# Layered graph network on one core: preparations that turn a tile ahead, joints moved aside, six spare products

## The chip, the cores and the metric

The kernel runs on one core of a Trainium2 chip. The metric is the device time of one execution in microseconds (us). Five engines with queues of their own work side by side: TensorE (PE, with its weight loads as PEld), VectorE (DVE), ScalarE (ACT), GpSimd (POOL, which here only issues indirect DMAs) and SyncE (SP, which only issues DMAs). They meet in semaphores. TensorE's clock has two levels, 1.2 and 2.4 GHz; the profile gives the granted clock as a share of the upper.

## The reference

Four layers over 4096 nodes with 128 features; each adds its result to `x`, and each reads the adjacency matrix (4096 x 4096, zeros and ones).

```python
# in front of every layer
h = jnp.maximum(_layernorm(x, axis=-1), 0.0)
# layer 0: attention over neighbours, 4 heads; then layer norm and relu
pair = Wlh[:, None] + Wrh[None]; e = einsum(leaky_relu(pair, 0.2), a); alpha = softmax(where(adj, e, -1e9))
# layer 1: scores h W_k h' + b_k chosen by adj == k, leaky relu, softmax, alpha @ h
e = jnp.einsum('knd,md->knm', hw, hidden) + b[:, None, None]
# layer 2: 4 heads of 32 features
Wx = (x @ W).reshape(N, H, OUT_F)
e = jax.nn.leaky_relu(e_src[:, None, :] + e_dst[None, :, :], 0.2)
alpha = jax.nn.softmax(jnp.where((adj == 0)[:, :, None], -jnp.inf, e), axis=1)
out = jnp.einsum('ijh,jhf->ihf', alpha, Wx)
# layer 3
return x + jnp.matmul(adj.astype(x.dtype), x)
```

## The kernel before

The nodes stand in 32 tiles of 128 rows. `xs` holds x, `rows` the rows that a layer multiplies, `cols` the same turned (features by nodes). Every engine has its own program, written out in order; loops are hardware loops over pairs of tiles, with the first and last pair often peeled. Nothing but this order and the semaphores decides what runs when.

**Preparation** (`prep_vector`, `prep_scalar`, `prep_tensor`, numbered by layer). VectorE makes the statistics of all 32 tiles (`row_stats_vector`: `bn_stats` a tile, then 32 `bn_aggr`, then a root on ScalarE). Then ScalarE normalises a tile into `hrow` (L346), TensorE transposes it into `prep_T` (L403), ScalarE copies it out (L365 into `hcol`, L367 or L369 into `cols`), and in layers 0 and 2 TensorE multiplies `hcol` with the weights into `prep_W` (L409, L412) before it transposes the next tile. In layer 0 ScalarE copies `prep_W` to `kvs` and SyncE stores it with three DMAs a tile (L1610, L1612); in layer 2 VectorE copies it to `rows` and `si` (L328, L329); in layer 1 ScalarE copies `hrow` to `rows` as well (L350).

**Layer 0** gathers the neighbours' rows with one indirect DMA per slot (L754), in an order of the nodes by degree. For tiles 0 to 7 that order is found during the preparation: VectorE counts degrees, SyncE sends the keys to memory and back (`ranks_sync`, L814, L816, in its queue behind tile 16's stores), VectorE ranks them (L553), TensorE does eight small products (L697, behind 12 pairs of tiles), GpSimd gathers tile 0's adjacency rows, VectorE makes its list, and the ring gathers start.

**Layer 1** per tile: scores of 512 columns (L1185), masks and softmax on VectorE and ScalarE, then the tail.

**The tail** (`tail_tensor`, `tail_evac`, `turn`) serves layers 1 and 2. A tile's probabilities, 128 x 4096, are transposed in 8 groups of 4 blocks (L1010, four groups ahead), ScalarE copies each group from PSUM to `pT_ring` (L1042), and TensorE multiplies the four blocks with `rows` (L1046 with 128 columns in layer 1, L1454 with 32 in layer 2). A product of float32 stands in the trace as two instructions, a transpose as one.

**Layer 2** begins with 32 products of 512 columns (L1443) that spread the destination scores over all partitions into `dbc`, copied by VectorE (even ones, L1313) and ScalarE (odd ones, L1395). Then per tile and head: ScalarE adds the source score (L1400; for head 3 VectorE, L1326), VectorE does the leaky relu (L1331) and adds the mask with a maximum (L1341), ScalarE takes the exponential (L1411) into `P2[h % 2]`, and the tail follows. In ScalarE's order an exponential stands between the two halves of a head's copies, and a sum for the next tile behind the second half, except in head 0. `P2` is `[cols, P2b]`: head 0's exponential may not be written before all spreading products have read `cols`.

**The joint** from layer 1 to 2: after the last tile SyncE loads layer 2's weights, VectorE makes sums and copies of them (`l2_weights_vector`) and then all statistics.

Of the kernel before, what the change touches and what calls it, by code (L numbers as in the profile page):

```python
# [6 lines left out]
F32 = mybir.dt.float32  # L7
# [13 lines left out]
BEHIND = 2  # L21
PART = 32
# [6 lines left out]
RANKS_AFTER = 12  # L29
# [83 lines left out]
def build(nc, x_in, adj, W_l, W_r, W_v, a0, ln_g, ln_b, W1, b1, W2, a2, out):  # L113
# [5 lines left out]
    with ExitStack() as ctx:  # L119
# [30 lines left out]
        brow = sb("brow", [P, D])  # L150

# [3 lines left out]
        def layer_sems(n, names):  # L155
# [5 lines left out]
                                + " w_ready w_out" * (n in (0, 2)) + " arow" * (n == 0)) for n in range(4)]  # L161
# [93 lines left out]
        w2s = sb("w2s", [P, D + HEADS], F32, z2)  # L255
        asd = sb("asd", [P, HEADS, 2, HD], F32, z2)
        wa = sb("wa", [P, D], F32, z2)
        wd = sb("wd", [P, HEADS], F32, z2)
        wrep = sb("wrep", [P, HEADS, P], F32, z2)
# [40 lines left out]
        def row_stats_vector(v, src, turn_no):  # L300

            own = (2 * T + 1) * turn_no
            with v.Fori(0, T // 4) as u:
                for k in range(4):
                    v.bn_stats(bst[:, 4 * u + k, :], src[:, 4 * u + k, :]).then_inc(stat_own, 1)
            v.wait_ge(stat_own, own + T)
# [14 lines left out]
        def prep_vector(v, n):  # L321

            q = prep_sems[n]

            def weights(u, p):
                t = 2 * u + p
                v.wait_ge(q["w_ready"], t + 1)
                v.tensor_copy(rows[:, t, :], pW[p][:, 0:D])  # L328
                v.tensor_copy(si[:, t, :], pW[p][:, D:D + HEADS]).then_inc(q["w_out"], 1)  # L329

            row_stats_vector(v, xs, STATS[n])
            if n == 2:
                weights(0, 0)
                weights(0, 1)
                with v.Fori(1, T // 2) as u:
                    weights(u, 0)
                    weights(u, 1)

        def prep_scalar(a, n):
# [3 lines left out]
            def normed(t, p):  # L343
                if not below(t, 2) and n < 3:
                    a.wait_ge(q["hT_ready"], t - 1)
                a.activation(rows[:, t, :] if n == 3 else hrow[p][:, :], xs[:, t, :], ACT.Relu,  # L346
                             bias=nmr[:, bass.ds(t, 1)], scale=rstd[:, bass.ds(t, 1)]).then_inc(q["hrow_ready"], 1)
                if n == 1:
                    a.wait_ge(q["hrow_ready"], t + 1)
                    a.copy(rows[:, t, :], hrow[p][:, :])  # L350
# [9 lines left out]
            def turned(t, p):  # L360
                a.wait_ge(q["hT_ready"], t + 1)
                if n in (0, 2):
# [3 lines left out]
                    if n == 2:  # L366
                        a.copy(cols[:, bass.ts(t, P)], pT[p][:, :])  # L367
                else:
                    a.copy(cols[:, bass.ts(t, P)], pT[p][:, :]).then_inc(q["hcol_ready"], 1)  # L369

            def two(u, last=False):

                for p in range(2):
# [3 lines left out]
                    if n < 3:  # L377
# [16 lines left out]
        def prep_tensor(e, n, between=None):  # L394
            q = prep_sems[n]

            def two(u):
                for p in range(2):
                    t = 2 * u + p
                    e.wait_ge(q["hrow_ready"], t + 1)  # L400
                    if not below(t, 2):
                        e.wait_ge(q["hcol_ready"], t - 1)
                    e.transpose(pT[p][:, :], hrow[p][:, :], ident[:, :]).then_inc(q["hT_ready"], 1)  # L403
                    if n in (0, 2):
                        e.wait_ge(q["hcol_ready"], t + 1)
                        if not below(t, 2):
                            e.wait_ge(q["w_out"], t - 1)
                        if n == 0:
                            e.matmul(pW[p][:, 0:D + KV], hcol[p][:, :], wall[:, :], start=True, stop=True)\  # L409
                             .then_inc(q["w_ready"], 1)  # L410
                        else:
                            e.matmul(pW[p][:, 0:D + HEADS], hcol[p][:, :], w2s[:, :], start=True, stop=True)\  # L412
                             .then_inc(q["w_ready"], 1)
            two(0)
            if between is None:
                with e.Fori(1, T // 2) as u:
# [1342 lines left out]
```

## Time and profile before

| | |
|---|---|
| median of 3 runs | 5508.32 us (5507.03 to 5509.13) |
| the profiled execution | 5507.86 us, span 5506.1 us |
| TensorE busy | 4772.0 us, 87% |
| VectorE busy | 2926.8 us, 53% |
| ScalarE busy | 2474.3 us, 45% |
| GpSimd busy | 1250.6 us, 23%, all of it in layer 0 |
| layer 0 | to about 1850 us |
| layer 1 with its preparation | about 1902 to 2596 us |
| layer 2 with its preparation | about 2596 to 5226 us |
| layer 3 | to the end |

Times in the trace count from the start of the span. A stage is read in two steps: the windows tell how busy each engine is there and which clock TensorE was granted, and the timelines tell the order and what ended an engine's idle time. A busy TensorE says nothing of its pace: the same instruction takes twice as long at the lower level.

### The profile page before, as it was taken

The page shows a single profiled execution, that of the slowest core. Times are in us where ns is not written, and L with a number is a line of the kernel's source. Part 1 is how long each engine was busy: PE and PEld are TensorE (multiplying, and loading weights), DVE is VectorE, ACT ScalarE, POOL GpSimd, SP SyncE. Part 2 cuts the span into 40 slices and gives each one's busy share as a digit, 9 for nine tenths or more (in the row PEclk, how much of TensorE's full clock was granted, in tenths as well). Part 3 has the DMA queues.
Part 4 walks back from the last instruction along what each step waited for, and adds up shares of the span by engine and source line. Part 5 has one row for each costly group of instructions (what it writes and reads, how often), then busy time and mean ns, then how long its engine had stood idle before and what let it go on. Part 6 is the DMA issues. An engine that isn't in the chain of part 4 may idle for free.

```text
span 5506.1 us, 64893 instructions
## 1 busy us (share of the span) xinstructions
PE 4772.0 (87%) x24354; PEld 4079.3 (74%) x24354; DVE 2926.8 (53%) x4758; ACT 2474.3 (45%) x2836; POOL 1250.6 (23%) x1341
## 2 busy tenths in 40 slices
PE   3677777777777479997799999999999999999979
PEld 1455555555555246666599999999999999999956
DVE  6357446456465446665554555455545554555354
ACT  2243042032011167775555555555555555555455
POOL 0777677677777200000000000000000000000000
PEclk6778787787788689999555555555555555555589
DMA  6565565465544312221000000000000000000076
GB/s 237 143 210 176 136 221 185 124 222 178 128 145 133 99 73 107 107 107 62 31 16 31 30 30 15 30 30 30 17 29 30 30 18 27 30 30 15 1 260 244
DMA packets 103419, 519.08 MB, mean 94 GB/s; under 512 B 26960, under 2 KB 40272, under 8 KB 82800
## 3 DMA queue, kind: packets, MB, share of 16 engines
q0 software_dynamic: 65088, 233.39, 14.6%
q1 hardware_dynamic: 38192, 283.87, 14.2%
q8 instruction: 82, 1.34, 0.1%
q14 instruction: 57, 0.47, 0.0%
HBM read 506.40 MB, written 10.77 MB: 94 GB/s over the span
## 4 chain that ended last, share of the span: by engine, by line
PE 66%; POOL 11%; DVE 10%; issue 6%; DMA 3%; ACT 2%; SPq 0%; DVEq 0%; ACTq 0%; POOLq 0%
PE pO L1454 29%; PE pX L1010 19%; POOL ring L754 10%; PE pS L1185 4%; PE pO L1046 4%; PE pO L1569 3%; DVE cand L442 2%; DVE ring L496 2%; PE pE L690 1%; DMA ring<-kv_rows,idx 1%; PE pK L682 1%; DVE key L435 1%; PE pK L685 1%; DVE top L458 1%; PE pXb L1558 1%
## 5 line engine op out<-in xcount | busy, mean ns | idle before, releaser
L1454 PEld LDWEIGHTS pO<-rows,pT_ring 128*128 128x128 f32 x8192 | 1873.8, 334 | 0.9 <-ACT pT_ring L1042 0.9
L1454 PE MATMUL pO<-rows,pT_ring 128*128 128x32 f32 x8192 | 1796.8, 384 | 0.5 <-ACT pT_ring L1042 0.5
L1042 ACT COPY pT_ring<-pX 128x512 f32<-128x512 f32 x1280 | 736.8, 584 | 1207.1 <-PE pX L1010 1188.5
L754 POOL DMA_INDIRECT ring<-kv_rows,idx x1216 | 1153.2, 948 | 384.0 <-issue 365.2
L1331 DVE SCALAR_TENSOR_TENSOR Z<-Z 128x4096 f32<-128x4096 f32 x128 | 566.5, 4425 | 1090.8 <-ACT Z L1400 1089.7
L643 ACT ACTIVATE kl<-pK 128x1024 f32<-128x1024 f32 (+3 forms) x168 | 157.2, 939 | 1151.2 <-PE pK L685 1151.2
L682 PE MATMUL pK<-ident,lrow 128*128 128x512 f32 (+1 forms) x624 | 401.6, 731 | 274.4 <-DMA ring<-kv_rows,idx 274.3
L1341 DVE CUSTOM_DVE_ANT_0 Z<-Z,mask 128x4096 f32<-128x4096 f32 x128 | 566.5, 4426 | 26.0 <-DVE Z L1331 26.0
L1010 PE MATMUL pX<-ident,cols 128*128 128x128 f32 x2048 | 559.8, 429 | 17.6 <-ACT cols L1411 17.6
L1010 PE MATMUL pX<-ident,P2b 128*128 128x128 f32 x2048 | 560.5, 429 | 0.0
L685 PEld LDWEIGHTS pK<-ident,ring 128*128 128x128 f32 x2432 | 382.9, 224 | 188.9 <-issue 187.9
L1010 PEld LDWEIGHTS pX<-ident,cols 128*128 128x128 f32 x2048 | 462.2, 263 | 18.4 <-ACT cols L1411 18.4
L1010 PEld LDWEIGHTS pX<-ident,P2b 128*128 128x128 f32 x2048 | 462.5, 263 | 0.0
L729 PE MATMUL pA<-ring,ident 128*128 128x512 f32 (+1 forms) x624 | 339.0, 708 | 103.0 <-DVE ring L496 103.0
L481 DVE TENSOR_TENSOR E<-pE,ring 128x112 f32<-128x112 f32 (+8 forms) x44 | 10.9, 270 | 740.9 <-PE pE L690 740.9
L685 PE MATMUL pK<-ident,ring 128*128 128x128 f32 x2432 | 377.2, 306 | 0.0
L1400 ACT ACTIVATE Z<-dbc,si 128x4096 f32<-128x4096 f32 x96 | 356.2, 3711 | 0.1
L729 PEld LDWEIGHTS pA<-ring,ident 128*128 128x128 f32 x624 | 143.6, 236 | 279.8 <-issue 262.7
L690 PE MATMUL pE<-ablk,kl 128*128 128x4 f32 x2432 | 300.9, 257 | 40.2 <-ACT kl L643 40.2
L690 PEld LDWEIGHTS pE<-ablk,kl 128*128 128x128 f32 x2432 | 303.1, 203 | 41.8 <-ACT kl L643 41.8
L682 PEld LDWEIGHTS pK<-ident,lrow 128*128 128x128 f32 x624 | 117.9, 231 | 291.6 <-DMA ring<-kv_rows,idx 253.4
L1185 PE MATMUL pS<-cols,hs 128*128 128x512 f32 x512 | 248.1, 623 | 37.2 <-ACT hs L1142 32.5
(173 smaller groups left out, 4781.6 us busy)
## 6 DMA issues: line engine op xcount, KB each, us to landing
adj<-in_adj_dram SPq DMA_DIRECT2D x96, 2048.0 KB, 8.1
pre_adj<-in_adj_dram SPq DMA_DIRECT2D x25, 2048.0 KB, 8.9
ring<-kv_rows,idx POOLq DMA_INDIRECT x1216, 2.8
first_adj<-in_adj_dram SPq DMA_DIRECT2D x4, 2048.0 KB, 16.9
adj_tile<-in_adj_dram SPq DMA_DIRECT2D x3, 2048.0 KB, 17.1
kv_rows<-kvs SPq DMA_DIRECT2D x64, 65.0 KB, 2.1
l_rows<-kvs SPq DMA_DIRECT2D x32, 64.0 KB, 1.9
rkeys<-rank_keys SPq DMA_DIRECT2D x4, 512.0 KB, 4.3
```

The costliest lines, as they stand in the source:

```text
L682: e.matmul(bank[:, b:b + m, :], left, ident[:, :].unsqueeze(1).to_broadcast([P, m, P]), start=True, stop=False)
L685: ins = e.matmul(bank[:, k, :], rows_in[:, k, 0:D], ident[:, :], start=False, stop=(k == b + m - 1))
L690: ins = e.matmul(scores_out[:, k, :], turned[:, k, :], ablk[:, :], start=True, stop=True)
L729: ins = e.matmul(pA[:, 0:m, :], ident[:, :], ring[:, at + k:at + k + m, D:2 * D], start=(k0 + k == 0), stop=(k0 + k + m == CAPS[r]))
L754: g.indirect_dma_start(out=out, out_offset=None, in_=rows_of, in_offset=bass.IndirectOffsetOnAxis(ap=index, axis=0))\
L1010: ins = e.transpose(pX[g % 4][:, k * P:(k + 1) * P], pbuf[:, j * P:(j + 1) * P], ident[:, :])
L1042: a.copy(pT_ring[:, at:at + 512], pX[g % 4][:, :]).then_inc(L["evac"], 1)
L1185: e.matmul(pS[c % 2][:, :], hs[p][:, :], cols[:, c * 512:(c + 1) * 512], start=True, stop=True)\
L1331: v.scalar_tensor_tensor(Z2[p][:, :], Z2[p][:, :], SLOPE, Z2[p][:, :], ALU.mult, ALU.max)\
L1341: v.tensor_tensor_reduce(Z2[p][:, :], Z2[p][:, :], mask2[:, :], 1.0, -3e38, ALU.add, ALU.max, zm2[p][:, :]).then_inc(L2["zmax"], 1)
L1400: a.activation(Z2[h % 2][:, :], dbc[:, h, :], ACT.Identity, bias=si[:, t, h:h + 1])\
L1454: lambda j, pT: e.matmul(pO[p][:, f], pT, rows[:, j, f], start=(j == 0), stop=(j == T - 1)), h == HEADS - 1)
```

## The change

Seven edits, all of order:

1. `prep_tensor` transposes tile t + 1 ahead of multiplying tile t, in all preparations.
2. Layer 0: the rank keys are sent behind tile 24's stores (`RANKS_SENT`), not tile 16's, and the ranking products stand behind 14 pairs of tiles, not 12.
3. Layer 1's preparation: VectorE does both copies (to `rows` and `cols`), ScalarE only normalises.
4. Layer 2's preparation: VectorE copies `prep_T` to `hcol` and, a tile later, `prep_W` to `rows` and `si`; ScalarE copies `hcol` to `cols`.
5. Layer 2's weights are loaded with layer 1's and made ahead of layer 1's masks; its statistics are made tile by tile inside layer 1 (`stats`), and only the aggregation follows the last tile.
6. Layer 2's start: head by head. Heads 0 and 1 are copied by both engines, head 2 by ScalarE, head 3 by VectorE; a head's sum starts when its part of `dbc` stands. `P2` is `[P2b, cols]`.
7. In layer 2's first tile, ahead of head 1's tail, TensorE does six products of 512 columns (`WARM`) whose result nobody reads.

```diff
-RANKS_AFTER = 12
+RANKS_AFTER = 14
+RANKS_SENT = 24
...
+            def kept_rows(t, p):
+                v.wait_ge(q["hrow_ready"], t + 1)
+                v.tensor_copy(rows[:, t, :], hrow[p][:, :]).then_inc(q["kept"], 1)
+                v.wait_ge(q["hT_ready"], t + 1)
+                v.tensor_copy(cols[:, bass.ts(t, P)], pT[p][:, :]).then_inc(q["hcol_ready"], 1)
...
+            def turned_and_weighed(t, p):
+                v.wait_ge(q["hT_ready"], t + 1)
+                if not below(t, 2):
+                    v.wait_ge(q["w_ready"], t - 1)
+                    v.wait_ge(q["kept"], t - 1)
+                v.tensor_copy(hcol[p][:, :], pT[p][:, :]).then_inc(q["hcol_ready"], 1)
+                if not below(t, 1):
+                    weights(t - 1, 1 - p)
...
             def turned(t, p):
-                a.wait_ge(q["hT_ready"], t + 1)
-                if n in (0, 2):
+                if n == 0:
+                    a.wait_ge(q["hT_ready"], t + 1)
                     if not below(t, 2):
                         a.wait_ge(q["w_ready"], t - 1)
                     a.copy(hcol[p][:, :], pT[p][:, :]).then_inc(q["hcol_ready"], 1)
-                    if n == 2:
-                        a.copy(cols[:, bass.ts(t, P)], pT[p][:, :])
                 else:
-                    a.copy(cols[:, bass.ts(t, P)], pT[p][:, :]).then_inc(q["hcol_ready"], 1)
+                    a.wait_ge(q["hcol_ready"], t + 1)
+                    a.copy(cols[:, bass.ts(t, P)], hcol[p][:, :]).then_inc(q["kept"], 1)
...
-                    if n < 3:
+                    if n in (0, 2):
                         turned(t, p)
...
                 for p in range(2):
                     t = 2 * u + p
-                    e.wait_ge(q["hrow_ready"], t + 1)
-                    if not below(t, 2):
-                        e.wait_ge(q["hcol_ready"], t - 1)
-                    e.transpose(pT[p][:, :], hrow[p][:, :], ident[:, :]).then_inc(q["hT_ready"], 1)
+                    if not (last and p == 1):
+                        turned(t + 1, 1 - p)
                     if n in (0, 2):
-                        e.wait_ge(q["hcol_ready"], t + 1)
-                        if not below(t, 2):
-                            e.wait_ge(q["w_out"], t - 1)
-                        if n == 0:
-                            e.matmul(pW[p][:, 0:D + KV], hcol[p][:, :], wall[:, :], start=True, stop=True)\
-                             .then_inc(q["w_ready"], 1)
-                        else:
-                            e.matmul(pW[p][:, 0:D + HEADS], hcol[p][:, :], w2s[:, :], start=True, stop=True)\
-                             .then_inc(q["w_ready"], 1)
+                        weighed(t, p)
...
+            def stats(t):
+
+                v.wait_ge(L1["o_read"], t + 1)
+                v.bn_stats(bst[:, t, :], xs[:, t, :]).then_inc(stat_own, 1)
...
-            pairs(v, tile)
-            v.wait_ge(L1["o_read"], T)
+            peeled_pairs(v, tile)
+            stats(T - 1)
+            row_scales_vector(v, STATS[2])
...
-        P2 = [cols, P2b]
+        P2 = [P2b, cols]
...
+        def by_scalar(k):
+
+            return k % 2 == 1 if k < 2 * GROUPS else k < 3 * GROUPS
...
+            spread(0)
             mask(0)
-            for h in range(2):
-                leaky(0, h)
-                masked(0, h)
+            spread(1)
+            leaky(0, 0)
+            masked(0, 0)
+            spread(3)
+            leaky(0, 1)
+            masked(0, 1)
...
+            for h in range(2):
+                spread(h)
+                a.wait_ge(L2["d_outV"], GROUPS // 2 * (h + 1))
+                a.wait_ge(L2["d_outA"], GROUPS // 2 * (h + 1))
+                sums(0, h)
+            spread(2)
+            exps(0, 0, 0)
...
-                    e.wait_ge(L2["d_outA" if k % 2 else "d_outV"], (k - 4) // 2 + 1)
+                    e.wait_ge(L2["d_outA" if by_scalar(k - 4) else "d_outV"], copied_upto(k - 4))
...
+                    if below(t, 1) and h == 1:
+                        for k in range(WARM):
+                            e.matmul(pS[k % 2][:, :], ident[:, :], rows[:, 0:4, :].rearrange("p t d -> p (t d)"),
+                                     start=True, stop=True)
...
-                if t == T // 2:
+                if t == RANKS_SENT:
                     ranks_sync(y, 0)
```

TensorE from layer 2's preparation on (`prep_T` the turned tile, `prep_W` the multiplied one, `pX` the spread scores or turned probabilities). Before:

```order
L403 MATMUL prep_T<-ident,hrow 128x128 [waits L2prep_hrow_ready,L2_wmade]
L412 MATMUL prep_W<-w2s,hcol 128x132 [waits L2prep_hcol_ready]
L403 MATMUL prep_T<-ident,hrow 128x128 [waits L2prep_hrow_ready]
...
L1443 MATMUL pX<-cols,wrep 128x512 [waits L2prep_w_out]
L1443 MATMUL pX<-cols,wrep 128x512 x3
L1443 MATMUL pX<-cols,wrep 128x512 [waits L2_d_outV]
L1443 MATMUL pX<-cols,wrep 128x512 [waits L2_d_outA]
...
L1443 MATMUL pX<-cols,wrep 128x512 [waits L2_d_outA]
L1010 MATMUL pX<-ident,cols 128x128 [waits L2_p_ready]
```

After:

```order
L428 MATMUL prep_T<-ident,hrow 128x128 [waits L2prep_hrow_ready,L2_wmade]
L428 MATMUL prep_T<-ident,hrow 128x128 [waits L2prep_hrow_ready]
L438 MATMUL prep_W<-w2s,hcol 128x132 [waits L2prep_hcol_ready]
L428 MATMUL prep_T<-ident,hrow 128x128 [waits L2prep_hcol_ready,L2prep_hrow_ready]
L438 MATMUL prep_W<-w2s,hcol 128x132 [waits L2prep_hcol_ready]
...
L438 MATMUL prep_W<-w2s,hcol 128x132 [waits L2prep_w_out,L2prep_hcol_ready] x2
L1509 MATMUL pX<-cols,wrep 128x512 [waits L2prep_w_out]
L1509 MATMUL pX<-cols,wrep 128x512 x3
...
L1509 MATMUL pX<-cols,wrep 128x512 [waits L2_d_outA] x9
L1509 MATMUL pX<-cols,wrep 128x512 [waits L2_d_outV] x4
L1047 MATMUL pX<-ident,P2b 128x128 [waits L2_p_ready,L2_d_outA,L2_d_outV]
```

In the preparation the transpose of the next tile now stands ahead of each product with `w2s`. The spreading products stand as before, but the last four wait for VectorE (`L2_d_outV`) and those before them for ScalarE (`L2_d_outA`), and the first transposes read `P2b`.

TensorE where head 0 of tile 0 ends and head 1 begins (`pT_ring` the turned blocks), after the change:

```order
L1524 MATMUL pO<-rows,pT_ring 128x32 [waits L2_evac]
L1524 MATMUL pO<-rows,pT_ring 128x32 x3
L1047 MATMUL pX<-ident,cols 128x128 x4
L1521 MATMUL pS<-rows,ident 128x512 x6
L1524 MATMUL pO<-rows,pT_ring 128x32 [waits L2_evac]
L1524 MATMUL pO<-rows,pT_ring 128x32 x3
L1047 MATMUL pX<-ident,cols 128x128 x4
```

The six products stand between the last transposes made ahead and head 1's first product, and wait for nothing of their own. Before there was nothing between these.

VectorE at layer 2's start (`dbc` the spread scores, `Z_0` and `Z_1` the scores of heads 0 and 1). Before:

```order
L1313 COPY dbc<-pX 128x512 [waits L2_d_ready] x16
L1318 TENSOR_SCALAR mask<-adj 128x4096 [waits L2_adj]
L1331 SCALAR_TENSOR_TENSOR Z_0<-Z_0 128x4096 [waits L2_z_in]
L1341 ISA Z_0,zm_0<-Z_0,mask 128x4096 [waits L2_mask,L2_own]
L1341 ISA zm_0 128x1
L1344 TENSOR_SCALAR nm_0<-zm_0 128x1 [waits L2_zmax]
```

After:

```order
L1369 COPY dbc<-pX 128x512 [waits L2_d_ready] x4
L1374 TENSOR_SCALAR mask<-adj 128x4096 [waits L2_adj]
L1369 COPY dbc<-pX 128x512 [waits L2_d_ready] x4
L1387 SCALAR_TENSOR_TENSOR Z_0<-Z_0 128x4096 [waits L2_z_in]
L1397 ISA Z_0,zm_0<-Z_0,mask 128x4096 [waits L2_mask,L2_own]
L1397 ISA zm_0 128x1
L1400 TENSOR_SCALAR nm_0<-zm_0 128x1 [waits L2_zmax]
L1369 COPY dbc<-pX 128x512 [waits L2_d_ready] x8
L1387 SCALAR_TENSOR_TENSOR Z_1<-Z_1 128x4096 [waits L2_z_in]
```

The 16 copies are now three blocks of 4, 4 and 8, and head 0's two passes stand ahead of the last eight.

SyncE in layer 0's preparation, after the change, behind tile 24's stores:

```order
L1682 DMA kv_rows<-kvs 64x260 [waits L0prep_w_out]
L1682 DMA kv_rows<-kvs 64x260
L1684 DMA l_rows<-kvs 128x128
L851 DMA rank_keys<-rkey 128x8 [waits L0_rkey]
L853 DMA rkeys<-rank_keys 128x1024 [waits L0_rkey_out]
L1682 DMA kv_rows<-kvs 64x260 [waits L0prep_w_out]
L1682 DMA kv_rows<-kvs 64x260
```

The key's two DMAs stood behind tile 16's stores before, eight tiles earlier in the queue.

## Rows read from the trace of the kernel before

**Rows 1.** Windows: stretch, its length, busy us of each engine, granted clock.

```profile
228.90:231.30 2.40, 2.40 (x25) 2.40 (x23) 0.00 (x0) 2.10 (x2) 1.79 (x3) 1.00 0.42 111
231.40:233.60 2.20, 2.20 (x11) 2.12 (x11) 0.00 (x0) 0.10 (x1) 1.60 (x2) 0.50 0.46 121
...
1980.00:1984.00 4.00, 3.02 (x12) 2.15 (x11) 3.97 (x4) 2.18 (x5) 0.00 (x0) 0.70 0.00 0
2020.00:2024.00 4.00, 2.93 (x14) 1.47 (x13) 2.81 (x2) 1.86 (x4) 0.00 (x0) 1.00 0.02 8
2725.00:5222.00 2497.00, 2497.00 (x12216) 2497.00 (x12214) 1293.84 (x660) 1374.17 (x1363) 0.00 (x0) 0.50 0.07 25
```

Engines stand as PE, PEld, DVE, ACT, POOL; behind the clock the share of the DMA engines and GB/s.

**Rows 2.** Timeline of TensorE: start, length, line, operation, count, idle before.

```profile
228.98 4.63 PE L690 MATMUL pE<-ablk,kl 128*128 128x4 f32 x32
...
1978.39 3.67 PE L1010 MATMUL pX<-ident,P 128*128 128x128 f32 x16 [5.89 <-ACT P L1160]
...
2557.02 1.06 PE L1046 MATMUL pO<-rows,pT_ring 128*128 128x128 f32 x8
...
2558.35 1.06 PE L1046 MATMUL pO<-rows,pT_ring 128*128 128x128 f32 x8
...
2617.06 0.45 PE L403 MATMUL prep_T<-ident,hrow 128*128 128x128 f32 x1 [20.99 <-ACT hrow L346]
...
2663.02 30.44 PE L1443 MATMUL pX<-cols,wrep 128*128 128x512 f32 x64 [0.56 <-DVE si L329]
2711.03 3.68 PE L1010 MATMUL pX<-ident,cols 128*128 128x128 f32 x16 [17.57 <-ACT cols L1411]
...
2725.22 1.75 PE L1454 MATMUL pO<-rows,pT_ring 128*128 128x32 f32 x8
...
2727.68 1.75 PE L1454 MATMUL pO<-rows,pT_ring 128*128 128x32 f32 x8
```

**Rows 3.** Timeline of VectorE in layer 2.

```profile
2707.06 4.42 DVE L1331 SCALAR_TENSOR_TENSOR Z<-Z 128x4096 f32<-128x4096 f32 x1
...
2716.21 4.41 DVE L1331 SCALAR_TENSOR_TENSOR Z<-Z 128x4096 f32<-128x4096 f32 x1
...
3034.11 2.35 DVE L1326 TENSOR_SCALAR Z<-dbc,si 128x4096 f32<-128x4096 f32 x1 [0.78 <-ACT P2b L1411]
...
3045.71 2.29 DVE L1318 TENSOR_SCALAR mask<-adj 128x4096 bf16<-128x4096 int32 x1
```

**Rows 4.** Timeline of ScalarE: copies, sum passes, an exponential.

```profile
2579.55 2.02 ACT L1042 COPY pT_ring<-pX 128x512 f32<-128x512 f32 x4
...
2694.17 7.31 ACT L1400 ACTIVATE Z<-dbc,si 128x4096 f32<-128x4096 f32 x2
...
3010.53 3.71 ACT L1411 ACTIVATE cols<-Z,nm 128x4096 f32<-128x4096 f32 x1
```

**Rows 5.** Timeline of SyncE's queue and of GpSimd in layer 0's preparation.

```profile
66.70 1.11 SPq L1610 DMA_DIRECT2D kv_rows<-kvs  x2
...
68.48 1.11 SPq L1610 DMA_DIRECT2D kv_rows<-kvs  x2
...
83.40 0.45 SPq L814 DMA_DIRECT2D rank_keys<-rkey  x1
...
137.20 0.99 POOL L776 DMA_INDIRECT agg_rows<-outb,perm  x1 [7.25 <-DVE tsum L472]
```

**Rows 6.** Timeline of TensorE in layer 1's preparation, first and last of 32.

```profile
1916.21 0.47 PE L403 MATMUL prep_T<-ident,hrow 128*128 128x128 f32 x1 [51.15 <-ACT hrow L346]
...
1948.83 0.48 PE L403 MATMUL prep_T<-ident,hrow 128*128 128x128 f32 x1 [0.41 <-ACT hrow L346]
```

**Rows 7.** Timeline of VectorE from layer 1's end into layer 2's preparation.

```profile
2596.19 0.35 DVE L1119 SCALAR_TENSOR_TENSOR xs<-pO,ri,xs 128x128 f32<-128x128 f32 x1 [8.71 <-PE pO L1046]
...
2613.08 2.22 DVE L308 BATCH_NORM_AGGREGATE mv<-bst 128x2 f32<-128x6 f32 x32
...
2618.71 0.29 DVE L328 COPY rows<-prep_W 128x128 f32<-128x128 f32 x1 [2.32 <-PE prep_W L412]
```

More of the change, by code:

```diff
@@ L21 @@
 BEHIND = 2
+WARM = 6
 PART = 32
@@ L160, in build @@
         prep_sems = [layer_sems(f"{n}prep", "hrow_ready" + " hT_ready hcol_ready" * (n < 3)
[L161 removed]
+                                + " kept" * (n in (1, 2)) + " w_ready w_out" * (n in (0, 2)) + " arow" * (n == 0)) for n in range(4)]
         layer_done = [sem(f"layer_done{n}") for n in range(3)]
@@ L345, in normed @@
                     a.wait_ge(q["hT_ready"], t - 1)
+                if not below(t, 2) and n == 1:
+                    a.wait_ge(q["kept"], t - 1)
                 a.activation(rows[:, t, :] if n == 3 else hrow[p][:, :], xs[:, t, :], ACT.Relu,
                              bias=nmr[:, bass.ds(t, 1)], scale=rstd[:, bass.ds(t, 1)]).then_inc(q["hrow_ready"], 1)
-                if n == 1:
-                    a.wait_ge(q["hrow_ready"], t + 1)
-                    a.copy(rows[:, t, :], hrow[p][:, :])
             def weighed(u, p):
@@ L421, in prep_tensor @@
                 between()
-                with e.Fori(RANKS_AFTER, T // 2) as u:
+                with e.Fori(RANKS_AFTER, T // 2 - 1) as u:
                     two(u)
+            two(T // 2 - 1, True)
         def settled(eng):
@@ L1127, in tile @@
                     mask(u + 1, p)
+                if not below(t, 1):
+                    stats(t - 1)
                 finish(u, p)
@@ L1290, in l2_sync, with copied_upto @@
                 y.dma_start(adj2[:, :], adj_tile(t)).then_inc(L2["adj"], 16)
+        def by_scalar(k):
+            return k % 2 == 1 if k < 2 * GROUPS else k < 3 * GROUPS
+        def copied_upto(k):
+            return sum(by_scalar(i) == by_scalar(k) for i in range(k + 1))
         def l2_weights_vector(v):
@@ L1309, in l2_vector, with spread @@
         def l2_vector(v):
-            for k in range(HEADS * GROUPS):
-                if k % 2 == 0:
+            def spread(h):
+                for k in range(GROUPS * h, GROUPS * (h + 1)):
+                    if by_scalar(k):
+                        continue
                     v.wait_ge(L2["d_ready"], k + 1)
-                    v.tensor_copy(dbc[:, k // GROUPS, (k % GROUPS) * 512:(k % GROUPS + 1) * 512], pX[k % 4][:, :])\
+                    v.tensor_copy(dbc[:, h, (k % GROUPS) * 512:(k % GROUPS + 1) * 512], pX[k % 4][:, :])\
                      .then_inc(L2["d_outV"], 1)
@@ L1391, in l2_scalar, with spread @@
         def l2_scalar(a):
-            for k in range(HEADS * GROUPS):
-                if k % 2 == 1:
+            def spread(h):
+                for k in range(GROUPS * h, GROUPS * (h + 1)):
+                    if not by_scalar(k):
+                        continue
                     a.wait_ge(L2["d_ready"], k + 1)
-                    a.copy(dbc[:, k // GROUPS, (k % GROUPS) * 512:(k % GROUPS + 1) * 512], pX[k % 4][:, :])\
+                    a.copy(dbc[:, h, (k % GROUPS) * 512:(k % GROUPS + 1) * 512], pX[k % 4][:, :])\
                      .then_inc(L2["d_outA"], 1)
```

77 lines of the change are left out of this document (51 added, 26 removed).

## The prediction, made before the changed kernel ran

> **What bounds the kernel now.** I read the windows by stage first, then the timelines of TensorE, ScalarE and VectorE in layer 2, then the joints. Layer 2 is the largest stage: in its stretch of 2497 us TensorE is busy all the time and its granted clock is 0.50, the lower level, 1.2 GHz [rows 1]. A group there (8 product instructions of 32 columns, 4 transposes) takes 2727.68 - 2725.22 = 2.46 us [rows 2], a head of 8 groups 19.6 us, 32 tiles of 4 heads 2512 us. In layer 1 the same group, with 128 columns, takes 2558.35 - 2557.02 = 1.33 us [rows 2] at a clock of 1.00, 2.4 GHz. ScalarE and VectorE are busy for 55% and 52% of layer 2 [rows 1], so they wait for TensorE. The question that outweighs all others is whether layer 2 can run at the upper level. The clock falls just before it: the spreading products end at about 2693.5, TensorE waits 17.57 us for the first exponentials, and starts at 1.2 GHz [rows 2]. Nothing after that raises it, though TensorE never pauses.
>
> **The spare products, and what layer 2 costs at 2.4 GHz.** The change puts 6 products of 512 columns (12 instructions) behind head 0. The 64 instructions of that shape in the spreading took 30.44 us, 0.48 us each with the first few at the lower level [rows 2]; so 12 cost 5.7 us, and at twice the time 11.4. I take 8: they start at 1.2 GHz, and a stretch like the start of that row comes first. In that row such a stream raised the clock, so I expect a rise here. From then on a group costs at least half of 2.46, 1.23 us, and at most the 1.33 of layer 1 with its wider products; I take 1.27, a head 10.2 us for TensorE alone. Now the other two matter. VectorE: from one head to the next 2716.21 - 2707.06 = 9.15 us, and per tile 2.35 us for head 3's sum, 2.29 for the mask and about 1 for finishing [rows 3]: (36.6 + 5.6) / 4 = 10.6 us a head. ScalarE: 4 copies in 2.02 us, 3.71 us for an exponential, 3.6 for a sum pass (7.31 for two) [rows 4]; 8 copies, one exponential and three quarters of a sum make 10.4 us. All three are near each other, and they don't overlap freely: TensorE has four groups copied ahead, and while ScalarE is away for a pass it eats them up. Half a head then takes 1.9 + 3.7 = 5.6 us against TensorE's 5.1, so TensorE waits some 0.5 us; one half in eight has no pass. Per head: (7 x 5.6 + 5.1) / 4 = 11.1 us. 127 heads at 11.1 in place of 19.6 give 1080 us. The bounds: 10.6 a head (VectorE never waits) 1143 us, 12.0 (a little more waiting) 965 us.
>
> **Does the clock stay up?** No row shows 32-column products at 2.4 GHz, so I bound by neighbours. For it: layer 1 keeps 1.00 over 2020 to 2024 although TensorE is busy 2.93 us of 4 [rows 1], a longer pause than 0.5 us; and the 32-column groups at 1.2 GHz are one steady mix that neither raises the clock nor had one to lose. Against it: in layer 0, 32 products of 4 columns without a pause began at 1.00 and the clock was 0.50 by 231.40 [rows 1, 2]. Products that stream few columns can lose the clock with no wait at all. Layer 2's mix lies between: two thirds of its time goes to short products, the rest to transposes of 128 columns.
>
> What transposes do is told by one row: after a pause of 5.89 us TensorE did 16 transposes and nothing else from 1978.39 on, in 3.67 us, 0.23 us each, which is the lower level's pace [rows 2], and the clock averages 0.70 over 1980 to 1984 [rows 1]: it rose when there had been transposes alone. So they feed it, and a third of layer 2's time is such work. I lean to "it stays", at not much better than even, since the pauses of 0.5 us are new and dilute the mix.
>
> The Trainium skill ("TensorE: Matmul & The Clock Gate", Part 4) says that transpose mode does not count as activity of the engine for its clock. By that rule layer 2 would fall back at once, and the time would be the first rival's; the row at 1978.39 speaks against it. The same page's last table says that the clock holds as long as no long idle gap separates bursts. By that the forecast stands; the row of layer 0 shows a fall without any gap, so I do not rest on it.
>
> **Layer 0's preparation.** The rank keys go out behind tile 24's stores in place of tile 16's. One tile's three stores take 68.48 - 66.70 = 1.78 us on SyncE's queue; the row at 66.70 is tile 9. At that pace tile 24 is through at 66.70 + 16 x 1.78 = 95.2, against 83.40 now [rows 5]: 12 us later. Behind the keys hang the ranking on VectorE, the permuted adjacency row, the list of tile 0 and the first ring gathers on GpSimd at 137.20, which waited for that list [rows 5]. Turning a tile ahead spares TensorE's wait for the copy, but that end of the preparation is not what comes last. The gathers then run issue after issue, so I let the delay through: +12 us. Bounds: 0, if slack in the later groups absorbs it, and +19, if the stores keep the present mean pace of (83.40 - 66.70) / 8 = 2.1 us and more.
>
> **Layer 1's preparation.** 32 tiles take 1948.83 - 1916.21 = 32.6 us [rows 6], 1.05 a tile, by ScalarE's normalising and two copies. Both copies go to VectorE: two of about 0.29 us [rows 7], plus a wait each. I take 0.72 a tile: -10 us (0 to -16). The weights for layer 2 and the masks now come behind it on VectorE; its next work there is the first scores, tens of microseconds later, so they cost nothing.
>
> **The joint.** Now VectorE's last update is at 2596.19, statistics over all tiles are aggregated from 2613.08 and TensorE starts at 2617.06 [rows 7, 2]. The loading and making of weights and 32 statistics lie between. They move into layer 1, where VectorE has room. What is left is one statistic (0.3), and the 2617.06 - 2613.08 = 4.0 us chain: about 4.8 us in place of 20.9. -16 us, and I see no reason for less than 14.
>
> **Layer 2's preparation.** 2617.06 to about 2663: 46 us, 1.43 a tile, a chain of transpose, ScalarE copy, product. Turned a tile ahead, the busiest engine is VectorE with two copies of 0.29 [rows 7], a very small one and waits: 0.9 us a tile. -17 us (-8 to -22).
>
> **Layer 2's start.** From the first spreading product at 2663.02 to the first transpose at 2711.03 it takes 48 us [rows 2]: 30 for products, then sums, VectorE's two passes (9.2 us) and an exponential in line. The new order starts the sum of head 0 after 8 products and puts VectorE's passes beside the rest. By my schedule: 10 us to the first sum, 8 to the second half's copies, 9.2 for VectorE, 5.5 for its eight copies of head 3: 33 to 36 us. -13 us (-5 to -16).
>
> **The sum**, against the profiled execution's 5507.9 (span 5506.1 and 1.8 around it; the median of the runs is 5508.3, the same for this purpose): 5507.9 - 1080 + 8 + 12 - 10 - 16 - 17 - 13 = 4392; as I cannot tell 1.25 from 1.27 us a group, I say **4390 us**, with 4320 to 4510 as this case's own range.
>
> **The rivals.**
> 1. *The clock falls back* within the first heads, as in layer 0's short products. TensorE is again at 19.6 us a head, and as now nothing lifts it. Left are the joints, less a head or two at the fast pace (some 8 us each): 5507.9 + 8 - 8 + 12 - 56 = 5464 us; 5435 to 5495 by the bounds.
> 2. *It falls back later*, at an unlucky meeting of pauses. Every head still to come costs 8.5 us more; halfway that is 4930 us.
> 3. *Slower.* The clock is lost as in 1, and VectorE becomes the chain of the preparations: each of its copies waits for TensorE and ScalarE in turn, so that a tile of layer 1's costs 1.5 us (+13) and of layer 2's 1.9 (+15), and the keys come 19 us late. 5507.9 + 19 + 13 + 15 - 16 - 13 = 5526 us. It decides above about 1.2 and 1.6 us a tile. VectorE's short copies speak against it.
>
> **How the numbers follow.** The forecast 0.55, rival 1 0.35, rival 2 0.05, rival 3 0.03, and 0.02 for joints that give nothing at a lost clock, which is no change. A difference of 0.2%, about 11 us, is what a measurement of this kernel can tell from none. Faster 0.95, same 0.02, slower 0.03. No range that leaves out one of the two large cases holds the time 8 times in 10, so it goes from 4320 to 5495.
>
> **What would show it.** The windows of layer 2: granted clock 1.00 and some 490 product and transpose instructions in 55 us, not in 100, TensorE with pauses of half a microsecond, ScalarE above 90% busy. If the clock is 0.50 there, the time of its fall and what TensorE did before it say which rival it was. The keys' row on SyncE's queue near 95 and the first ring gather near 149 show the price in layer 0; TensorE's first transpose of layer 2's preparation within 5 us of VectorE's last update shows the joint. The forecast is wrong if the spare products do not raise the clock, if the mix cannot hold it, or if ScalarE and VectorE hold each other up beyond 12 us a head.

## The result: 5346.9 us, with layer 2 fast for 170 us and slow for the rest

The changed kernel takes 5346.89 us (median of 4, 5344.1 to 5348.67), the kernel before 5508.47; the ratio is 0.9707 (0.969 to 0.9723). That is 162 us less, where 1118 were forecast. The joints moved nearly as forecast; layer 2 did not. Windows of the changed kernel (columns as in [rows 1]):

```profile
2700.00:2860.00 160.00, 155.98 (x1404) 150.61 (x1403) 141.76 (x73) 149.09 (x156) 0.00 (x0) 1.00 0.15 54
2860.00:2864.00 4.00, 4.00 (x40) 4.00 (x38) 2.41 (x4) 4.00 (x3) 0.00 (x0) 1.00 0.05 8
2864.00:2868.00 4.00, 1.57 (x12) 1.33 (x11) 4.00 (x1) 4.00 (x5) 0.00 (x0) 0.91 0.02 4
2868.00:5080.00 2212.00, 2197.16 (x10729) 2193.04 (x10728) 1145.62 (x614) 1203.71 (x1196) 0.00 (x0) 0.50 0.08 27
```

The clock did rise (its mean over 2696 to 2700 is 0.92), stayed at 1.00 for some 170 us, fell near 2867, and then was 0.50 to the end of the layer. TensorE's timeline of the same kernel shows the rise, at the spare products, and the fall:

```profile
2637.15 13.82 PE L1509 MATMUL pX<-cols,wrep 128*128 128x512 f32 x26 [0.45 <-DVE si L336]
...
2670.78 1.97 PE L1047 MATMUL pX<-ident,P2b 128*128 128x128 f32 x16 [0.79 <-DVE dbc L1369]
...
2691.75 1.75 PE L1524 MATMUL pO<-rows,pT_ring 128*128 128x32 f32 x8
2693.32 1.09 PE L1047 MATMUL pX<-ident,cols 128*128 128x128 f32 x4
2694.20 6.52 PE L1521 MATMUL pS<-rows,ident 128*128 128x512 f32 x12
2700.56 0.97 PE L1524 MATMUL pO<-rows,pT_ring 128*128 128x32 f32 x8
...
2863.62 0.63 PE L1047 MATMUL pX<-ident,P2b 128*128 128x128 f32 x4
2866.69 1.39 PE L1524 MATMUL pO<-rows,pT_ring 128*128 128x32 f32 x8 [2.43 <-ACT pT_ring L1079]
2867.89 1.09 PE L1047 MATMUL pX<-ident,P2b 128*128 128x128 f32 x4
2868.78 1.75 PE L1524 MATMUL pO<-rows,pT_ring 128*128 128x32 f32 x8
```

Eight products of 32 columns take 1.75 us before the spare products and 0.97 behind them. Then TensorE stands still for 2.43 us, and from 2867 on it is at 1.75 again. The row puts the pause down to ScalarE's copy. ScalarE's timeline:

```profile
2863.59 2.21 ACT L1079 COPY pT_ring<-pX 128x512 f32<-128x512 f32 x4
2865.49 3.92 ACT L1473 ACTIVATE cols<-Z,nm 128x4096 f32<-128x4096 f32 x1
```

Product and copy go group by group, so the first of the four copies, begun at 2863.59, would have been enough, and even the last was done by 2865.8, 0.9 us ahead of TensorE's next product. It was something else. What held TensorE is shown by the instructions that its queue carries out itself, among them the jump back at the end of a loop (`COMPARE_BRANCH`). Here are those of the loop's line (L1099, `peeled_pairs`), in layer 2, with minimum, median and maximum duration in ns, and first and last start. The changed kernel, first at this one jump, then at all 13 of that stretch:

```profile
L1099 PEldq COMPARE_BRANCH  x1: 4178/4178/4178, 2862.2 to 2862.2; - x1
L1099 PEldq COMPARE_BRANCH  x13: 3327/3572/4178, 2862.2 to 4750.7; - x13
```

and the kernel before, where the same line is L1062:

```profile
L1062 PEldq COMPARE_BRANCH  x13: 207/208/211, 3025.8 to 4909.9; - x13
```

The jump back of TensorE's loop over two tiles took 0.21 us before and takes 3.3 to 4.2 us now, every lap. The one at 2862.23 ends at 2866.41, and the next product starts at 2866.69: TensorE went on until 2864.25, so it had some 2 us of work queued, and then had nothing to do. The page of the profile tells the same in its list of DMA queues, in a row that one passes over easily. The changed kernel:

```profile
q8 instruction: 199, 3.26, 0.3%
```

and before:

```profile
q8 instruction: 82, 1.34, 0.1%
```

117 packets more, of 16 KB. In one lap at the lower level (3178 to 3335) the changed kernel has 9 of them; in the lap from 3026 to 3183 before there is none. 13 x 9 = 117.

### The profile page after: what moved, and what is told of

It is laid out like the page before. It is cut to its first block, busy times and chain, and to the rows that moved or that the text cites. A ratio compares the mean times of both kernels' runs of the same rounds, so it can differ in the third digit from the quotient of the medians.

```text
span 5346.9 us, 64991 instructions
## 1 busy us (share of the span) xinstructions
PE 4632.9 (87%) x24366; PEld 3934.5 (74%) x24366; DVE 2946.9 (55%) x4854; ACT 2447.0 (46%) x2740; POOL 1252.0 (23%) x1341
## 4 chain that ended last, share of the span: by engine, by line
PE 58%; ACT 3%; issue 2%; DVE 1%; ACTq 0%; DVEq 0%
PE pO L1524 26%; PE pX L1047 17%; PE pS L1233 5%; PE pO L1083 4%; PE pO L1641 3%; PE pXb L1630 1%; ACT pT_ring L1079 1%; ACT Z L1462 1%; PE pX L1509 0%; PE prep_W L438 0%; ACT cols L1473 0%; ACT P2b L1473 0%; ACT hs L1190 0%; PE prep_T L428 0%; DVE Z L1613 0%
## 5 line engine op out<-in xcount | busy, mean ns | idle before, releaser
L1524 PEld LDWEIGHTS pO<-rows,pT_ring 128*128 128x128 f32 x8192 | 1768.2, 317 | 19.9 <-ACT pT_ring L1079 14.6
L1524 PE MATMUL pO<-rows,pT_ring 128*128 128x32 f32 x8192 | 1706.0, 370 | 9.6 <-ACT pT_ring L1079 7.7
L680 ACT ACTIVATE kl<-pK 128x1024 f32<-128x1024 f32 (+3 forms) x168 | 157.4, 940 | 1163.8 <-PE pK L722 1163.8
L1047 PE MATMUL pX<-ident,cols 128*128 128x128 f32 x2048 | 532.7, 412 | 0.0
L1047 PE MATMUL pX<-ident,P2b 128*128 128x128 f32 x2048 | 530.1, 411 | 0.8 <-DVE dbc L1369 0.8
L1047 PEld LDWEIGHTS pX<-ident,cols 128*128 128x128 f32 x2048 | 438.6, 252 | 0.0
L1047 PEld LDWEIGHTS pX<-ident,P2b 128*128 128x128 f32 x2048 | 436.4, 250 | 1.6 <-DVE dbc L1369 1.6
L518 DVE TENSOR_TENSOR E<-pE,ring 128x112 f32<-128x112 f32 (+8 forms) x44 | 10.9, 269 | 744.3 <-PE pE L727 744.3
```

The lines of the kernel that those rows point to most:

```text
L1047: ins = e.transpose(pX[g % 4][:, k * P:(k + 1) * P], pbuf[:, j * P:(j + 1) * P], ident[:, :])
L1524: lambda j, pT: e.matmul(pO[p][:, f], pT, rows[:, j, f], start=(j == 0), stop=(j == T - 1)), h == HEADS - 1)
```

## The theory, and what could stand against it

**Theory A.** Instructions come to TensorE in blocks of 16 KB. The loop of layer 2 does two tiles a lap and is 1611 instructions long (768 weight loads, 768 matmuls and 75 of the queue's own between two jumps of the trace), the same in both kernels. What changed is where it lies. The start of each packet, against the instruction of the loop at which TensorE's queue then stood (worked out from the start times of the loop's register instructions, changed kernel, lap from 3023.6 on):

```
packet 3099.82: between instruction  805 and  830, less 3 x 256:  37 to 62
packet 3127.59: between instruction 1081 and 1106, less 4 x 256:  57 to 82
packet 3151.32: between instruction 1333 and 1358, less 5 x 256:  53 to 78
packet 3175.85: between instruction 1584 and 1609, less 6 x 256:  48 to 73
```

The bounds of all four rows fit if a packet starts every 256 instructions (16 KB are then 64 bytes each) and the first bound lies 57 to 62 instructions into the loop. (The first two of the lap come later, behind the refill at the jump.) So the loop starts at 194 to 199 in a block, ends at 1805 to 1810, and touches 8 blocks of 256, the last with 13 to 18 instructions. In the kernel before, by a count that no trace shows, it starts 63 instructions earlier, at 131 to 136, and touches 7. A run below bears the count out: with 60 instructions put ahead of that loop its packets come 76.2, 103.7, 127.7 and 152.2 us into a lap, those of the changed kernel 76.2, 104.0, 127.7 and 152.2. By the theory 7 blocks all stay in TensorE's buffer; with 8 they don't, the jump waits for a fetch, TensorE runs dry, and the clock falls. Of the 63 instructions the spare products make 24; the rest would be those of the new orders of work.

The Trainium skill ("Runtime: NRT & Kernel Launch", Instruction fetch mechanics) gives 16 KiB blocks of 256 instructions, 128 KiB for TensorE (8 blocks), and a fetch for a jump whose target isn't held; the packets agree with the block, and here a loop that touches 8 of them is not kept. It also says that the target must lie in the current window of 2 pages. The loop before, with 7 blocks and no packet in its laps, shows otherwise.

**Theory B.** The mix of short products loses the clock sooner or later, and the long jump is a coincidence. **Theory C.** There are both.

## The experiments

**Moved, and nothing else.** The input never takes layer 1's branch for other adjacencies. Waits written there are not executed but move all that lies behind them (two waits are taken as one instruction, so 192 as 96; the runs below bear on this too):

```diff
             with e.If(flag(e, 1) > 0):
                 any_tensor(e)
+                for _ in range(192):
+                    e.wait_ge(consts, 4)
             with e.Else():
                 l1_tensor(e)
```

> The changed kernel, with 96 instructions that nobody executes: they stand on TensorE in the branch for non-binary adjacency of layer 1, which this input does not take. What is executed is the same, in the same order; everything of TensorE from layer 1 on lies 96 instructions further in memory. In the changed kernel the profile shows that the jump back of layer 2's loop on TensorE takes 3.3 to 4.2 us in each lap (0.21 us in the kernel before), with 16 KB instruction packets in every lap (none after the first lap before); at the first of them, 2862.23, TensorE stands 2.43 us and the clock goes from 1.00 to 0.50. Theory A (the loop's place in instruction memory: it touches 8 blocks of 256 instructions instead of 7, and no longer stays in TensorE's buffer): jumps back take 0.2 us, no instruction packets in laps 2 and on, no long pause, and the clock stays at 1.00 through layer 2: 5347 - 113 heads x 8.5 us = about 4390 us (4370 to 4420). Theory B (the mix of short products loses the clock anyway, the long jump is a coincidence or an effect): the place changes nothing, 5300 to 5400 us. Theory C: the jump is healed, but the clock falls at another meeting of pauses: between 4450 and 5300 us.

Measured: 4367.77 us (4366.01 to 4370.06), ratio 0.7935 (0.7922 to 0.7948). Its loop's jumps, its windows in layer 2 and its row of instruction packets:

```profile
L1099 PEldq COMPARE_BRANCH  x14: 76/208/215, 2856.4 to 3995.3; - x14
```

```profile
2700.00:2860.00 160.00, 155.83 (x1407) 150.59 (x1405) 143.28 (x72) 153.16 (x158) 0.00 (x0) 1.00 0.14 50
2860.00:2870.00 10.00, 9.75 (x92) 9.52 (x91) 9.69 (x6) 7.74 (x10) 0.00 (x0) 1.00 0.00 0
2870.00:4080.00 1210.00, 1178.55 (x10625) 1140.05 (x10624) 1120.59 (x575) 1141.46 (x1187) 0.00 (x0) 1.00 0.13 45
```

```profile
q8 instruction: 84, 1.38, 0.1%
```

The executed program is the same to the instruction, and 979 us are gone. The clock stays at 1.00 from the spare products to the end of layer 2, so the mix of short products holds it, and Theory B falls. So does C: TensorE's longest pause in 1360 us there is 0.25 us. ScalarE is busy for 94% of that stretch, VectorE for 93%, TensorE for 97%.

**Other distances**: 48, 232 and 248 instructions (96, 464 and 496 waits).

> As the run with 96 unexecuted instructions, with 48. Control for Theory A: by the places where instruction packets start in the changed kernel's trace, its loop begins some 57 to 62 instructions ahead of a block's end; 48 more leave it 9 to 14 ahead of it, and it still touches 8 blocks. Theory A: jumps back of 3 to 4 us in every lap as in the changed kernel, the clock falls at the first, 5330 to 5360 us. If instead any shift heals it (a matter of the jump's own target or of alignment within a block), it gives some 4390 us. Theory B: 5347 us too.

> The same with 232: the loop begins 170 to 175 instructions behind a block's start and ends 6 to 11 instructions ahead of the seventh block's end. Theory A: jumps of 0.2 us, clock 1.00 to the end of layer 2: 4368 us within 10. Rival (further is worse, or the bound lies elsewhere): 5345 to 5385 us. 16 instructions decide over 1000 us if the theory is right.

> The changed kernel with 248 unexecuted instructions, so that layer 2's loop begins some 186 to 191 instructions behind a block's start and runs 5 to 10 instructions into an eighth block. Theory A: long jumps again, the clock falls at the first: 5345 to 5385 us. Rival (any move beyond 62 heals, or only the old place was bad): about 4368 us.

Measured, with the loop's place in its block:

| kernel | starts at | blocks | jump back, median | time (us) |
|---|---|---|---|---|
| changed | 194 to 199 | 8 | 3.57 | 5346.89 |
| + 48 | 242 to 247 | 8 | 3.36 | 5379.63 |
| + 96 | 34 to 39 | 7 | 0.21 | 4367.77 |
| + 232 | 170 to 175 | 7 | 0.21 | 4368.79 |
| + 248 | 186 to 191 | 8 | 3.52 | 5344.75 |

Seven blocks end at 1792, so a loop of 1611 must start at 181 or earlier. Sixteen instructions that nobody executes, from 232 to 248, decide about 976 us. Theory A holds at each. It would not if each wait were an instruction of its own: 96 waits would then put the loop at 34 to 39, and its jumps would be short. With 48 instructions the loop has only 9 to 14 in its first block. TensorE stands 4.59 us at the first jump there and 2.4 to 3.0 us in each later lap, though the clock is low, and a lap takes 159.9 us in place of 157.4: that is the 33 us more. A second fetch, of the block that follows at once behind the jump, would explain it; no run tells the two fetches apart.

**A long jump alone.** The kernel before, with 60 unexecuted instructions (120 waits), and once more for more executions:

> The kernel before, with 60 instructions that nobody executes in the same branch, so that its layer 2 loop touches 8 blocks too (it begins some 120 to 125 instructions ahead of a block's end now). Theory A: jumps back of 3 to 4 us and instruction packets in every lap of layer 2, as in the changed kernel, but the time stays at 5508 us within 10, since at the lower clock four groups of transposes and products (2.45 us each) are queued ahead and TensorE does not run dry; so a place in memory alone costs nothing there. Rival: the long jumps cost about 2 us each, 14 of them 28 us: 5536 us. If the jumps stay at 0.2 us, Theory A is wrong on blocks.

> The kernel before with 60 unexecuted instructions once more, for more executions. One of its two gave 5374.66 us, with the clock at 1.00 from the first heads of layer 2 to the first long jump back, and no spare products in it; the other 5508.62 us. If the rise is a matter of chance in the first transposes of layer 2, some executions again give about 5375 and others 5508; if it was a single event, all give 5505 to 5512. No execution can give 4400: the first long jump takes the clock down.

Measured in the second: 5510.62 us (11 executions, 5508.47 to 5512.08) against 5506.52, ratio 1.0006 (0.9997 to 1.0015). Its jumps and its window in layer 2:

```profile
L1062 PEldq COMPARE_BRANCH  x13: 3317/3492/3886, 3026.5 to 4914.2; - x13
```

```profile
2725.00:5200.00 2475.00, 2474.50 (x12090) 2470.87 (x12090) 1294.44 (x660) 1367.71 (x1352) 0.00 (x0) 0.50 0.07 26
```

The jumps are as long, and cost nothing that the interval can tell: at the lower level the queued groups cover them (0.5 us of idle TensorE in 2475). The defect of place can't be seen until something else makes the kernel fast. One of the first two executions took 5374.66 us, though (the other 5508.62), and its trace shows why:

```profile
2711.49 3.68 PE L1010 MATMUL pX<-ident,cols 128*128 128x128 f32 x16 [17.57 <-ACT cols L1411]
2715.70 1.10 PE L1454 MATMUL pO<-rows,pT_ring 128*128 128x32 f32 x8 [0.54 <-ACT pT_ring L1042]
```

The same 16 transposes as in [rows 2], at the lower level's pace, and behind them the products at the upper. The clock had risen, with no spare product, and fell again at the first long jump: at 2888.8 it takes 3.9 us, TensorE stands 2.10 us until 2892.90, and the granted clock is 1.00 over 2888 to 2892, 0.66 over the next 4 us and 0.50 behind them. The kernel before, which ran beside all experiments, has two times as well: of its 53 executions 49 took 5500.9 to 5509.1 us, and 4 took 4391.6 to 4396.2, three of these among nine of one session. None of the 4 has a trace, but their mean granted clock is 0.88, that of the moved kernel, and not 0.68. Its loop has short jumps, so the likely reading is that the clock, once up, stayed up. Comparisons here are with the 49; against the 4, the moved kernel gains some 26 us.

**The parts.** The changed kernel without the spare products (`WARM = 0`), and the kernel before with nothing but them:

> The changed kernel without the six spare products (this also moves the loop 24 instructions back, to 7 blocks, by Theory A). All that is left is preparations, joints and the order of layer 2's start. If the spare products made the rise, the clock stays at 0.50 in layer 2 and the time is that of the kernel before, 5508.5, + 12 (rank keys) + 2 (end of layer 0) - 10 (layer 1's preparation) - 16 (joint) - 13 (layer 2's preparation) - 14 (layer 2's start) = 5469 us (5455 to 5485). Rival: the rise came from elsewhere, then the clock is high and, with the loop in 7 blocks, the time is about 4380 us.

> The kernel before with nothing but the six spare products ahead of head 1's tail in layer 2's first tile. Its loop lies 24 instructions further, still in 7 blocks. Theory A: the products raise the clock and nothing takes it down, so nearly the whole gain stands without any other edit: 5506 - (5461 - 4368), the difference that spare products and place made together in the changed kernel, = 4413 us (4395 to 4430); jumps back 0.2 us. Rival (the change's other edits, as the new start of layer 2, are needed for the rise or to hold it): 5500 to 5515 us.

Measured: without, 5460.77 us (5460.29, 5461.24), with short jumps and the clock at 0.50 over layer 2. Alone, 4409.75 us (4408.95 to 4411.23), ratio 0.8011 (0.7998 to 0.8025), jumps 0.21 us. Six products, in a kernel whose loop lies well already, make nearly the whole gain; everything else in the change is 42 to 45 us (4409.75 - 4367.77; 5506.2 - 5460.8). The same run gives what the kernel before takes when its clock rises by itself: 4409.75 less 6.5 for the products and 8.7 for head 0 is an estimate of 4394.6 us, and those 4 took 4391.6 to 4396.2.

**What a long jump takes and spare products give back.** The changed kernel at its own place, the spare products in every lap:

```diff
-                    if below(t, 1) and h == 1:
+                    if p == 0 and h == 1 and not last:
```

> The changed kernel at its own place (long jumps back), with the six spare products ahead of head 1 of every even tile of layer 2, so once in each lap of the loop. Theory A: each long jump takes the clock down, and each set of spare products brings it back one head later. Per lap against the version with short jumps: 2.4 us pause + one head at the lower level 8.5 + 12 spare instructions 6.5 = 17 us, 15 times: 4368 + 260 = about 4630 us (4560 to 4720). Rival (the rise in tile 0 needed something else of layer 2's start): no rise later, 5347 + 15 x 6.5 to 10 = 5450 to 5500 us.

Measured: 4590.58 us. Its timeline behind the first long jump, and its windows:

```profile
2865.95 1.91 PE L1524 MATMUL pO<-rows,pT_ring 128*128 128x32 f32 x8 [2.09 <-ACT pT_ring L1079]
...
2885.73 6.76 PE L1521 MATMUL pS<-rows,ident 128*128 128x512 f32 x11
```

```profile
2866.00:2886.00 20.00, 20.00 (x97) 20.00 (x98) 19.46 (x10) 7.12 (x10) 0.00 (x0) 0.50 0.01 2
2886.00:2890.00 4.00, 4.00 (x6) 1.61 (x6) 0.68 (x1) 4.00 (x2) 0.00 (x0) 0.56 0.58 160
2890.00:2970.00 80.00, 77.15 (x679) 73.15 (x677) 61.40 (x33) 71.66 (x76) 0.00 (x0) 1.00 0.12 46
```

At each of its 13 long jumps TensorE stands 1.58 to 2.12 us and the clock goes down, and each time the next set of products brings it back; two more sets, ahead of the first long jump and behind the last, find it up. (4590.6 - 4367.8) / 15 = 14.9 us per set, where 17 were expected; with 5.3 us each for the two idle sets it is 16.3 a fall. This is a remedy where the place can't be chosen, at a quarter of what the loss costs.

**The rank keys.** On the moved kernel, `RANKS_SENT` 16 and then 10 (the latter with `RANKS_AFTER = 12`):

> The run with 96 unexecuted instructions, with the rank keys sent behind tile 16's stores again. In the changed kernel the keys went out at 95.68 (83.40 before), TensorE then waited 19.74 us for the ranking, and the first ring gather came at 150.60 (138.50 before). My term for this edit was +12 us: so 4367.8 - 12 = 4356 us (4351 to 4360), and the faster version. Rival (slack in layer 0's groups absorbs it): 4368 us.

> As the run with keys behind tile 16's stores (4355.6 us), with the keys behind tile 10's and the ranking products behind 12 pairs. VectorE had the keys ready at 68.26 there and they went out at 81.03; tile 10's stores are issued by 69.9. So the keys leave 11 us earlier, the ranking ends some 11 us earlier, and the first ring gather comes at about 125 in place of 136.4: 4355.6 - 11 = about 4345 us (4342 to 4350). Rival: something else than the keys sets the first gather or the first groups (the rows' stores, the adjacency gather's own 9 us): 4352 to 4357 us.

> The run with the keys behind tile 10's stores once more. Three of its four executions took 4342.2 to 4343.9 us, one 6868.42 with no profile. If that one is an accident of the chip, all or nearly all executions now give 4340 to 4346 us. If the edit itself can go wrong, some of eleven or so do again. The kernel before ran beside it: three of its nine executions took 4393.1 to 4396.2 us, six 5500.9 to 5508.3, so its clock, too, sometimes rises at layer 2's start and then stays, as in the moved kernel before; if that is chance, it may show again (4395) or not (5506), and nothing lies between, since its loop touches 7 blocks and has no long jump.

Measured: 4355.57 us (4349.3 to 4355.97), 12.2 less; then 4343.16, and 4344.04 in the repetition (6 executions, 4343.17 to 4363.96). The first ring gather of the 16 came at 136.42 in place of 150.60 in the changed kernel and 138.50 in the kernel before:

```profile
136.42 0.98 POOL L791 DMA_INDIRECT ring<-kv_rows,idx  x1 [0.30 <-issue]
```

and in the changed kernel:

```profile
150.60 0.98 POOL L791 DMA_INDIRECT ring<-kv_rows,idx  x1 [0.30 <-issue]
```

and in the kernel before:

```profile
138.50 0.97 POOL L754 DMA_INDIRECT ring<-kv_rows,idx  x1 [0.30 <-issue]
```

This edit of the change was a loss of 12 us, and its opposite is a gain: of the 14.2 us by which the gather comes earlier, 12.2 come through. With 10 the gather comes at 125.23, where 125 was expected, 11.2 us earlier still, and the time falls by 12.4. This version is the fastest: 4344 us, 21% under the kernel before, or 1% under its 4 executions of 4391.6 to 4396.2. One execution of it took 6868.42 us and has no profile; its granted clock is on record as 1.00, so a lost clock is not what made it long. It did not come again among six, and its cause stays open.

## Why the prediction was wrong

**The step that failed** is "Does the clock stay up?", and the list of what can stop TensorE behind it. I looked for the fall in the mix and in ScalarE's passes. Both were harmless: the moved kernel keeps 1.00 over 1210 us with exactly that mix and with the pauses that ScalarE's passes make (0.25 us at 2864.20, and none longer; I had expected 0.5). Left out was TensorE's supply of instructions. I counted what the change adds to the executed work, 12 instructions, and not that it moves 1611 others by 63. The two rows to read were the kernel before's: jumps of 0.21 us and 82 packets, in a loop 45 instructions short of the bound (181 - 136). With the place of the loop in the changed program the rest could have been worked out; that 7 blocks are the bound only the experiments showed. Rival 2, "it falls back later", is what happened by its outcome, with a chance of 0.05; its reason, an unlucky meeting of pauses, was wrong, and its price, taken at halfway, also: it fell after 15 of 127 heads ((2866.7 - 2700.6) / 11.1), and the other 112 cost 19.6 - 10.9 = 8.7 us each, 974 of the 979 us between the changed kernel and the moved one.

The rest, term by term:

| term | forecast | measured | from |
|---|---|---|---|
| the spare products raise the clock | yes | yes | 2694.20 |
| the 12 instructions | +8 (5.7 to 11.4) | 6.5 | 2694.20 |
| a head at 2.4 GHz | 11.1 | 11.1; 10.9 over the layer | below |
| rank keys | +12 | +12.1; undone, 12.2 less (gather 14.2 earlier) | 150.60 - 138.50 |
| layer 1's preparation | -10 | -10 | 1930.68 to 1952.64 |
| layer 0's end | none | +2.4 | 1930.68 - 1916.21 = 14.5, less 12.1 |
| the joint | -16 | -16.2 | below |
| layer 2's preparation | -17 (-8 to -22) | -13.0 | 2637.15 - 2604.19 |
| layer 2's start | -13 | -14.4 | 2670.78 - 2637.15 |

For a head: the exponentials of the changed kernel's ScalarE start 11.1 us apart at 2.4 GHz, and the moved kernel does 10,625 instructions of 96 a head in 1210 us, 10.9 us a head.

```profile
2843.26 3.79 ACT L1473 ACTIVATE cols<-Z,nm 128x4096 f32<-128x4096 f32 x1
...
2854.38 3.86 ACT L1473 ACTIVATE P2b<-Z,nm 128x4096 f32<-128x4096 f32 x1
```

For layer 1's preparation, TensorE's first and last rows (answering to [rows 6]), and for the joint VectorE's last update and TensorE's first transpose, 4.7 us apart in place of 20.9:

```profile
1930.68 0.86 PE L428 MATMUL prep_T<-ident,hrow 128*128 128x128 f32 x2 [51.17 <-ACT hrow L376]
...
1952.64 0.97 PE L428 MATMUL prep_T<-ident,hrow 128*128 128x128 f32 x2 [0.30 <-ACT hrow L376]
...
2604.19 0.77 PE L428 MATMUL prep_T<-ident,hrow 128*128 128x128 f32 x2 [4.81 <-ACT hrow L376]
```

```profile
2599.50 0.35 DVE L1164 SCALAR_TENSOR_TENSOR xs<-pO,ri,xs 128x128 f32<-128x128 f32 x1 [8.31 <-PE pO L1083]
```

Layer 2's preparation gave 4 us less than forecast: I took 0.9 us a tile from VectorE's copies alone; it is 32.96 / 32 = 1.03. What sets it there was not tested. With the clock held the sum was right within 22 us: 4390 forecast, 4367.8 measured, 25 of it by the head's 0.2 us times 127, with 3 given back by the other terms. That is not luck: each of the other terms but layer 2's preparation came within 3 us of its forecast. With the clock lost the first rival's 5464 is met by the kernel without spare products, 5460.8.

On the rule that transposes don't count (the Trainium skill, "TensorE: Matmul & The Clock Gate", Part 4): the row at 2711.49 speaks against it again. That kernel's TensorE had stood 17.57 us, did 16 transposes, and the clock was up at its first product. It came so in 1 of 13 executions, so transposes can be followed by a rise and mostly are not; the prediction's "they feed it" says more than its one row shows.

## What to carry to other kernels

Compare the instruction packets and the durations of the loops' jumps of two kernels before explaining anything by the work itself: a loop of many hundred instructions has a place in memory, and an edit far ahead of it moves it. Where TensorE's clock has a high and a low state that both last under the same work, one pause of 2 us can cost a thousand, so look for every source of such a pause, and measure more than a few executions. A defect that costs nothing at the low level can still throw a kernel back to it, as in the execution of 5374.66 us.

## What was not expected of the hardware

- A jump back in a loop that touches 8 blocks of 256 instructions costs TensorE 3.3 to 4.2 us a lap with 9 packets of 16 KB; one that touches 7 costs 0.21 us and none.
- One mix (32-column products and transposes) held either level: 0.50 over 2475 us with TensorE busy all the time, 1.00 over 1210 us with TensorE busy for 97%. Pauses of up to 0.25 us in layer 2, and of up to 1.07 us in layer 1 (2022.06 in the kernel before, 1.00 over the whole of that layer's tiles), left the upper level alone; the pause of 2.43 us in the changed kernel, and all 13 of 1.58 to 2.12 us with spare products in every lap, ended it.
- Without spare products the clock rises at layer 2's start in some executions only: by their times 4 in 53 of the kernel before, and 1 in 13 of the same kernel moved. What decides it was not tested.
